# Last tile's maxima from stacked queries, subtracted by products over 96 rows; bias rows issued by SyncE

### Which function is being tuned?

```python
q = (xq @ Wq + bq).reshape(B, Lq, nh, dh)
kv = (xkv @ Wkv + bkv).reshape(B, Lkv, 2, nh, dh)
k, v = kv[:, :, 0], kv[:, :, 1]
scores = jnp.einsum('bqhd,bkhd->bhqk', q, k) / jnp.sqrt(jnp.float32(dh))
attn = jax.nn.softmax(scores, axis=-1)
out = jnp.einsum('bhqk,bkhd->bqhd', attn, v).reshape(B, Lq, H)
return x_q + (out @ Wp + bp)
```

### Which lines change?

- MROWS goes from 40 to 96: the table of maxima and the two tables that pick from it have 96 rows; rows beyond the 16 with maxima hold zeros on the maxima's side.
- The last tile's most products are single ones over the 96 rows of the stacked queries, as in the other tiles; copies of the keys and their eight transfers are gone.
- The four transfers of the first layer's bias rows are issued by SyncE, between unit loads 1 and 2, in place of ScalarE.
- Every slot and delay of the order tables is set anew.

```diff
-MROWS = 32 + HEADS // 2
+MROWS = STACK
...
-            return NMS[0:PAIRS, h, :], NMS[32:MROWS, h, :], PAIRS
+            return NMS[0:PAIRS, h, :], NMS[32:32 + PAIRS, h, :], PAIRS
...
                 unit_load(0)
                 unit_load(1)
+
+                sp.wait_ge(vector_bias1, upto(vector_bias1, ("bias1", 0), "b"))
+                for i, part in enumerate((BRH, BRL)):
+                    for b in range(BATCH):
+                        row = STACK + 2 + i
+                        sp.dma_start(raw(VWD[row:row + 1, b, :]), raw(part[:, :])).then_inc(bias_placed, 16)
                 unit_load(2)
...
-            def unstack(key):
-
-                sp.wait_ge(tensor_z, upto(tensor_z, ("z", LAST, NU - 1), "z"))
-                for dst, first in ((LKH, 0), (LKL, 64)):
-                    for r in range(GROUPS):
-                        sp.dma_start(raw(dst[32 * r:32 * r + 32, :, :, :]),
-                                     raw(KS[1][first:first + 32, 2 * r:2 * r + 2, :, :])).then_inc(last_keys_placed, 16)
...
                 t, u = key[1:]
                 c, s = divmod(u, NSUB)
                 b = t // TPB
-                if t == LAST:
-                    if u == 0:
-                        pe.wait_ge(last_keys_placed, 16 * 2 * GROUPS)
-                        pe.wait_ge(vector_query, upto(vector_query, ("query", LAST), "q1"))
-                elif s == 0 and c % 2 == 0:
+                if s == 0 and c % 2 == 0:
                     pe.wait_ge(pair_placed[c // 2], 16 * 3 * (t + 1))
...
-                bank = S[:, ring_of[key][0], 0:2 * CTX]
-                if t == LAST:
-                    r, f = divmod(c, 2)
-                    rows, columns = slice(32 * r, 32 * r + 32), slice(P * s, P * s + P)
-                    keys_high, keys_low = (k[rows, f, :, :].rearrange("p j n -> p (j n)") for k in (LKH, LKL))
-                    exact(bank, (QH[rows, f, columns], QL[rows, f, columns]), (keys_high, keys_low), True, True).then_inc(tensor_most, 1)
-                else:
-                    mm(bank, QS[0:STACK, c, P * s:P * s + P],
-                       KS[b][0:STACK, c, :, :].rearrange("p j n -> p (j n)"), start=True, stop=True).then_inc(tensor_most, 1)
+                mm(S[:, ring_of[key][0], 0:2 * CTX], stack_of(t)[0:STACK, c, P * s:P * s + P],
+                   KS[b][0:STACK, c, :, :].rearrange("p j n -> p (j n)"), start=True, stop=True).then_inc(tensor_most, 1)
```

More of the change, by code:

```diff
@@ L250 @@
     "tensor": {
-        "norm": 1.3, "qx": 0.4, "prob": 0.86, "keyx": 0.3, "qx_last": 0.6,
+        "norm": 1, "qx": 0.37, "prob": 1.4, "keyx": -0.1, "qx_last": 0.04,
     },
     "scalar": {
-        "cv": -3.8, "ck": -0.1, "fold": 0, "vw": 0.5, "vt": 0.29, "w2": 0.57, "keyx": 0.6, "norm": 1.7, "att": 0.5,
-        "logit": 1.61, "z": 0.51, "h": 0.3, "gate": 0.4, "qx": 0.4, "query": -0, "row": 1.16, "score": -0.06,
-        "out": 0.3, "xhat_last": -0.1, "qx_last": 0.4, "query_last": 0.2, "row_last": -0.9, "score_last": 0.1,
@@ L257 @@
-        "raw_last": -0.2, "out_last": 0.7,
+        "cv": -3.6, "ck": 0, "fold": 0.2, "vw": 0.5, "vt": 0.5, "w2": 0.4, "keyx": 0.2, "norm": 1.7, "att": 1.05,
+        "logit": 1.5, "z": 0.8, "h": 0.16, "gate": 0.5, "qx": 0.4, "query": 0.2, "row": 0.2, "score": 0.23,
+        "out": 1.1, "xhat_last": -0.6, "qx_last": 0.2, "query_last": 0.2, "row_last": 0.5, "score_last": 0.4,
+        "raw_last": -0.1, "out_last": 3.7,
     },
     "vector": {
-        "fold": -0.7, "vw": 0.64, "vt": 0.52, "w2": 0.52, "att": 0.1, "route": 0.3, "logit": 1.5, "z": 1.03,
@@ L261 @@
[L261 to L264, removed]
+        "fold": -0.1, "vw": 0.6, "vt": 0.33, "w2": 0.99, "att": 0.1, "route": 0.5, "logit": 1.6, "z": 1, "evac": 0.4,
+        "query": 0.7, "most": 0.4, "row": 0.3, "proj": 3, "last": -1.4, "key": 0.54, "mod": 0.1, "bq": -0, "cb": 0.6,
@@ L265 @@
+        "res_last": -1.5, "qn_last": -0.9, "shift_last": -1.6, "qlow_last": 0.9, "query_last": 2.2, "most_last": 0.6,
+        "row_last": 1.4, "proj_last": -5.4, "dup_last": 1.3, "sums_last": -1, "out_last": 0.7, "outl_last": -0.2,
     },
     "gpsimd": {
-        "h": 0.6, "ln": 0.8, "qn": -0.2, "low": 1, "keyn": 1.4, "split": 1.9,
+        "h": 0.1, "ln": 0, "qn": 0.2, "low": 0.63, "keyn": 0.9, "split": -0.3,
     },
     "sync": {
-        "query": 10.5, "row": -4.5, "proj": -3.6, "last": 0.5, "key": -0.2, "place": 10.8, "query_last": 6.1,
@@ L271 @@
-        "row_last": -1.7, "stack_last": -2.6,
+        "query": 8.8, "row": -1.9, "proj": 0.5, "last": -0.9, "key": -1.9, "place": 13.3, "query_last": 2,
+        "row_last": -3.8, "stack_last": 2.1,
     },
@@ L280 @@
 PLAN = {
[L281 to L287, removed]
+    "dup": (37.1, 47.6), "za": -0.55, "step": 1.99, "z": 0.4, "h": 1.7, "p": 3.33, "again": -22.9, "vw": -69,
+    "ln": 0.3, "norm": 2.9, "low": 6.5, "att": 7.8, "prob": 9.2, "route": 12.6, "logit": 15.4, "res": 17.6,
+    "qn": 18.5, "shift": 18.5, "xhat": 19.5, "qx": 19.6, "qlow": 19.7, "query": 20.56,
+    "most": (22.09, 22.36, 24.24, 25.05, 25.63, 26.36, 27.41, 27.72), "row": (29.1, 40),
+    "stack": (15.2, 19.8, 20.3, 23.4), "score": (31.8, 32, 32.1, 33.7, 34, 34.4, 34.4, 34.5, 34.7, 35.5, 35.6, 35.6),
+    "value": (33.9, 34.9, 36, 36.3), "raw": (35.2, 36.7), "sum": (36.6, 36.9), "sums": (37.7, 56.4),
+    "out": (38.9, 61), "outl": (43.2, 95.3), "proj": 44.2, "last": (18.3, 64.4), "reload": 58.6, "init": 6.8,
 }
@@ L291 @@
     0: {
-        "most": (21.97, 22.93, 23.44, 24.8, 25.52, 26.91, 27.34, 28.59), "res": 17.4, "qn": 17.5, "qx": 18.4,
-        "outl": (43, 97.7),
+        "qlow": 19.5, "xhat": 18.5, "qn": 17.5, "most": (21.9, 22.93, 23.4, 24.47, 26.55, 27.09, 27.44, 28.4),
+        "qx": 18.4, "res": 17.1,
     },
     1: {
-        "row": (28.9, 39.6), "z": 0.6,
+        "z": 0.62,
     },
     2: {
-        "most": (21.91, 22.05, 23.48, 25.2, 25.55, 26.54, 27.45, 28.1),
+        "norm": 1.7,
     },
     3: {
-        "vw": 0.59,
+        "norm": 1.7, "vw": 0.9, "again": -6.1,
@@ L303 @@
     },
     5: {
-        "most": (22.19, 22.37, 23.84, 25.21, 26.15, 27.21, 27.62, 28.43),
+        "value": (33.8, 34.8, 35.8, 36),
     },
     6: {
[L308 to L311, removed]
-    },
@@ L313 @@
-    7: {
[L314 to L318, removed]
+        "proj": 48.3, "row": (28.8, 37.2), "most": (21.92, 22.02, 24.83, 25.98, 26.72, 27, 27.39, 27.48),
@@ new lines @@
+        "value": (31.72, 31.74, 34.05, 34.63), "raw": (33.6, 35.1),
+        "score": (30.6, 30.68, 30.78, 31.37, 31.38, 31.64, 31.95, 31.97, 32.01, 32.32, 32.68, 33.47),
+    },
+    7: {
+        "qn": 17.6, "query": 17.64, "qlow": 17.2, "qx": 17.34, "out": (26.2, 33.5), "last": (46.5, 46.6),
+        "sums": (26.7, 32.4), "za": -0.3,
+        "score": (21.4, 21.9, 22.3, 22.4, 22.5, 22.7, 23.6, 23.6, 23.8, 23.8, 24, 24.2), "row": (20.44, 21.05),
+        "step": 1.96, "xhat": 17.54, "raw": (23.7, 26.6), "outl": (35.2, 35.4),
+        "most": (19.3, 19.9, 20, 20.1, 20.1, 20.1, 20.4, 20.6), "value": (23, 23.3, 24.6, 24.7), "dup": (24, 30.1),
@@ L321 @@
 SETUP = {
[L322 to L326, removed]
+    "vw": (1.55, 2.68, 3.57, 4.12, 5.52, 7.95, 8.66), "vt": (0.81, 2.05, 2.94, 3.93, 6.81, 9.16, 10.73),
+    "unit": (0.1, 2.37, 3.46, 4.37, 5.66, 8.97, 10.96), "w2": (6.73, 10.06, 10.97, 12.92, 14.58, 18), "norm": -0,
+    "low": 1.74, "att": 2.1, "prob": 2.58, "route": 3.5, "logit": 7, "cb": 4, "bq": 13.2, "split": (11, 15.6),
+    "keyn": (10.5, 12), "keyx": (12.9, 14.2), "key": (13.8, 17.8), "mod": (9.1, 9.8, 10.5, 11.2), "ck": 11.5,
+    "fold": (0.5, 12.32), "late": (-3.3, 11.9), "ln": -2, "silu": -1.9, "group": 0.8, "gsplit": 4.2, "setup2": -18.2,
     "bias1": -8.1,
-    "fill": (120.07, 120.22, 120.24, 120.66, 121.14, 121.3, 122.04, 127.49, 127.92, 128.2, 128.92, 129.37, 129.68, 131.25),
-    "sel": 115.5, "unstack": 112.2, "bias2": (33.8, 37),
+    "fill": (119.8, 119.82, 120.22, 120.55, 120.57, 121.61, 121.81, 127.12, 127.74, 129.14, 129.31, 130.58, 130.82, 131.92),
+    "sel": 115, "bias2": (29.8, 31.9),
 }
@@ L367, in schedule @@
             place(SETUP[name][i], (name, i))
-    for name in ("sel", "unstack"):
-        place(SETUP[name], (name, 0))
+    place(SETUP["sel"], ("sel", 0))
     for i in range(2):
@@ L614, in build @@
         assert spare <= experts_at + 4 * 2 * (NU - 1) * D
-        LKH, LKL, after = run(weights_at + 2 * 4 * KC * ZCOLS, [
-            ("last_keys_high", [P, KC, 2, CTX], F32R), ("last_keys_low", [P, KC, 2, CTX], F32R)])
-        assert after <= weights_at + 2 * 4 * KC * ZCOLS + 4 * ZCOLS
         NMS, SELT, SELB, after = run(weights_at + 2 * 4 * KC * ZCOLS + 4 * ZCOLS, [
@@ L696, in build @@
         maxima_placed = sem("maxima_placed")
-        last_keys_placed = sem("last_keys_placed")
         stored = sem("stored")
@@ L911, in reload @@
                 sp.dma_start(X[:, t % SLOTS, :, :], tokens_of(a["x"], t + SLOTS)).then_inc(x_loaded[t % SLOTS], 16)
```

(6 more changed lines are left out.)

### Where does the old version spend its time?

One profiled execution on the slowest core, in us unless ns is written; L12 is line 12 of the kernel. 1 busy time (PEld: TensorE's weight loads), 2 busy tenths in 40 slices (PEclk: granted clock), 3 DMA queues, 4 the chain that ended last, 5 costly groups with the idle time before them and its releaser, 6 DMA issues.

```text
span 462.1 us, 9615 instructions
## 1 busy us (share of the span) xinstructions
PE 448.3 (97%) x3629; PEld 396.5 (86%) x3629; DVE 292.1 (63%) x748; ACT 225.7 (49%) x487; POOL 169.7 (37%) x181
## 2 busy tenths in 40 slices
PE   7889999999999999999999999999999998899997
PEld 6578899999998899889989998999899887795556
DVE  1684537754754984589549945975599379355236
ACT  2775644254377446644573466527633743432241
POOL 5355456343441471145414722473432243001000
PEclk9999999999999999999999999999999999875569
DMA  8587212222001301240002001100200022030001
GB/s 311 176 298 261 78 62 59 59 57 53 18 4 23 94 24 35 58 117 1 28 17 76 1 28 38 33 0 27 58 13 4 25 69 57 4 85 7 0 1 45
DMA packets 16517, 27.80 MB, mean 60 GB/s; under 512 B 3736, under 2 KB 8536, under 8 KB 16344
## 3 DMA queue, kind: packets, MB, share of 16 engines
q1 hardware_dynamic: 15832, 27.16, 20.0%
q10 hardware_dynamic: 640, 0.04, 0.1%
HBM read 15.94 MB, written 2.10 MB: 39 GB/s over the span
## 4 chain that ended last, share of the span: by engine, by line
PE 81%; DVE 10%; ACT 4%; issue 2%; DMA 1%; ACTq 1%; SPq 0%
PE hidden_banks L1677 7%; PE hidden_banks L1679 7%; PE hidden_banks L1678 7%; PE token_bank L1677 5%; PE score_banks L2050 5%; PE score_banks L1684 5%; PE token_bank L1678 5%; PE token_bank L1679 5%; PE value_bank L2073 4%; PE score_banks L2020 4%; PE value_bank L2076 3%; PE score_banks L2055 2%; PE score_banks L2052 2%; PE hidden_banks L1902 2%; PE value_bank L1684 2%
## 5 line engine op out<-in xcount | busy, mean ns | idle before, releaser
L1609 POOL TENSOR_TENSOR hidden_low<-hidden,hidden_high 128x512 fp32r<-128x512 f32 x56 | 72.6, 1296 | 134.0 <-ACT hidden_high L1073 133.9
L1133 ACT ACTIVATE exp_ring<-score_banks 128x512 f32<-128x512 f32 x96 | 53.6, 599 | 45.9 <-PE score_banks L2050 28.8
L1464 DVE TENSOR_REDUCE head_maxima<-score_banks 128x2 f32<-128x308 f32 x128 | 54.8, 472 | 17.3 <-PE score_banks L2020 11.4
L1677 PE MATMUL hidden_banks<-normed_high,hidden_w_high 128*128 128x256 f32 x224 | 64.5, 288 | 0.0
L1678 PE MATMUL hidden_banks<-normed_high,hidden_w_low 128*128 128x256 f32 x224 | 62.5, 279 | 0.0
L1679 PE MATMUL hidden_banks<-normed_low,hidden_w_high 128*128 128x256 f32 x224 | 62.4, 279 | 0.0
L1065 ACT ACTIVATE hidden<-hidden_banks 128x512 f32<-128x512 f32 x56 | 33.4, 597 | 50.3 <-PE hidden_banks L1902 50.2
L1677 PE MATMUL token_bank<-expert_out_high,hidden_high 128*128 128x256 f32 x192 | 55.3, 288 | 1.0 <-issue 0.7
L1073 ACT CAST hidden_high<-hidden 128x512 fp32r<-128x512 f32 x56 | 34.7, 620 | 42.2 <-DVE hidden L1381 40.1
L1678 PE MATMUL token_bank<-expert_out_high,hidden_low 128*128 128x256 f32 x192 | 53.5, 279 | 0.0
L1679 PE MATMUL token_bank<-expert_out_low,hidden_high 128*128 128x256 f32 x192 | 53.5, 278 | 0.0
(11 more groups left out here) (291 smaller groups left out, 1132.8 us busy)
## 6 DMA issues: line engine op xcount, KB each, us to landing
unit_weights<-units SPq DMA_DIRECT2D x7, 768.0 KB, 5.3
query_stack<-queries_high SPq DMA_DIRECT2D x56, 64.0 KB, 2.0
tokens<-x SPq DMA_DIRECT2D x8, 256.0 KB, 4.3
query_stack<-queries_low SPq DMA_DIRECT2D x28, 64.0 KB, 2.0
w_slice<-units SPq DMA_DIRECT2D x7, 256.0 KB, 2.9
out<-tokens SPq DMA_DIRECT2D x7, 256.0 KB, 2.1
w_T<-folds SPq DMA_DIRECT2D x6, 256.0 KB, 5.1
pair_keys<-keys_high SPq DMA_DIRECT2D x16, 77.0 KB
```

The lines of the kernel that those rows point to most:

```text
L1133: nc.scalar.activation(E[:, w % ERING, :], S[:, ring_of[key][0], :], ACT.Exp).then_inc(scalar_score, 1)
L1464: v.tensor_reduce(MX[:, s, first:first + step + 1:step], S[:, ring_of[key][0], 0:2 * CTX].rearrange("p (j n) -> p j n", j=2), AX.X, ALU.ma ...
L1609: nc.gpsimd.tensor_tensor(SL[:, ring(t, u), :], TB[:, ring(t, u), :], raw(SH[:, ring(t, u), :]), ALU.subtract).then_inc(gpsimd_h, 1)
L1677: mm(out_, lh, rh, start=start, stop=False, skip_group_check=skip)
```

### How fast was the old version?

| | |
|---|---|
| time, median of 3 runs | 466.98 us (463.16 to 467.07) |
| profiled execution | 464.27 us, its span 462.1 us |
| TensorE, VectorE, ScalarE, GpSimd busy | 97%, 63%, 49%, 37% |
| granted clock, mean | 0.956 |
| most products of the last tile (with a value group of the tile before among them) | 407.35 to 419.8 us |
| score and value products of the last tile | 422.4 to 451.5 us |
| one group of 16 value products at half clock | 1.01 + 0.85 us |

### What was predicted before the run?

TensorE was taken to bound the kernel in the last tile, without a gap from 422.4 to 451.5 us, mostly at half clock. Score products, value groups and trouble summed to 467 - 15 - 1 + 1 = 452 us, range 446 to 459.

### Did it help?

The kernel now needs 5.6% less time.

| | before | after |
|---|---|---|
| median | 467.02 us (463.16 to 467.68, 4 runs) | 439.37 us (438.87 to 442.07, 4 runs) |
| span of the profiled execution | 462.1 us | 437.3 us |
| mean granted clock in it | 0.956 | 1.00 |
| end of the last tile's low queries | 407.25 us | 403.49 us |
| most products of the last tile | 407.35 to 419.8 us | 406.90 to 414.2 us |

The ratio to the kernel before is 0.9436, 95% interval 0.9372 to 0.95: faster by 27.6 us. The predicted 452 us and its range (446 to 459) are too high. In what follows one execution, of 469.36 us, of the kernel with 40 rows, stacked queries and old tables was in the chip's slower state and is left out of that kernel's ratio.

The account below looks back on a forecast made before the run.

Parts of the forecast that it names:

- The distance between starts of neighbouring products: Last tile's score and maxima products: 0.51 us pitch drops to about 0.24 us at half clock, 0.12 at full.
- The clock: Last tile's score stage: half clock with TensorE busy throughout is a sign of the few rows in use.
- the 15 us between the two: Last tile's twelve steps of four products: 24.5 us before, counted as 9.5 us after, so 15 us go.
- The four value groups: Last tile, 1.86 us each before: perhaps 1 to 2 us more gained if the clock returns; 1 us booked.
- 16 us for the rows: Last tile in the sum: 15 us off the score products and 1 us off the value groups.
- Stacked maxima: Last tile's most products: groups wait for three transfers, end near 419.5 us; no loss, but the clock falls in gaps.
- The order tables: Reordered tables and the four bias transfers on SyncE among the unit loads: 1 us of trouble added.
- The rival that was named: Last tile: 0.51 us pitch has another cause and stays, products idle 4 us for queries: 471 us; slower by over 1% 0.02.

### Why was the prediction wrong: the distance between products was read rightly, the order tables and the value groups were mis-sized?

The main cause of the measured gain is the height of the second product of each score pair. In the last tile every product of 96 rows that makes scores is followed by one that subtracts the maxima, which had 40 rows before. With 96 rows instead of 40 for the maxima, and nothing else changed, the kernel took 447.16 us, 19.9 us less than the 467.1 us before; the whole change took 439.37 us. With 40 rows put back in the changed kernel it took 457.29 us. The second cause is the new order tables: with the old ones the changed kernel took 448.04 us, 8.7 us more. The forecast was 452 us.

1. **The distance between starts of neighbouring products: right.** The step read the 0.51 us between starts as the price of going between operands that fill different parts of the array. With 40 rows it was 0.31 us at full clock and 0.51 at half; with 96 or with 72 it was 0.12 and 0.21. So going from 96 to 40 rows and back cost 0.19 us a product at full clock and 0.30 at half. That is the length of a weight load (0.19 and 0.29 us). With 96 or 72 rows each load started one product early and was hidden; with 40 it started together with its own product. The Trainium skill, in "TensorEngine Tiling (Array Packing)", Key Properties, states: "Changing tiling mode (not just tile) drains the TensorE"; its Tiling Modes list modes of 128, 64 and 32 rows. If 40 rows run in a 64-row mode and 72 rows in the 128-row one, the two runs agree; in which mode a product ran, no trace here shows.

2. **The clock: right in direction, too small in size.** The step took the half clock, with TensorE busy, as a sign of the few rows in use. In the changed kernel with 40 rows the clock was full when the score stage began and fell within 3 us without a gap; with 96 rows it stayed full. Whether it falls for the few rows or for the changes between 96 and 40 was not separated for these pairs. The step counted 24.5 us for the 48 score products before and 9.5 us after. They took 22.3 us, as the clock came back for a while (12 of them were 0.31 us apart), and 6.9 us, waits and one projection group of 0.5 us included. So the 15 us between the two came out (15.4), but with its terms 2.2 and 2.6 us too high, which is luck. The four value groups were booked at 1 us, "perhaps 1 to 2"; they went from 6.8 to 3.8 us, so this term was 2 us too small. The sum held 16 us for the rows; the median of the kernel with the rows alone is 19.9 us lower. In its profiled execution the score and value stage took 11.4 us, 17.7 less than before, and some 1.3 us more lie ahead of the last queries, where the clock had fallen in the execution of the kernel before. The Trainium skill's "TensorE: Matmul & The Clock Gate", Part 1, tells of the clock by how busy the engine has been. In the trace before, TensorE had no gap from 428 to 432 us and the granted clock was 0.50, so busy time as the trace counts it doesn't tell the clock here.

3. **Stacked maxima: no loss and no gain, right on the old tables.** The step said that the transfers would eat what the fewer products save, and that the clock would fall in the gaps. With the old order it did just that: TensorE waited 3.23 us, the clock was 0.50 from 412 to 416 us, and the kernel took 448.04 us against 447.16 us with the rows alone. With the new order the transfers started at 403.52 us instead of 407.28, and the clock stayed at 1.00, so there the step doesn't hold.

4. **The order tables: the failed step.** The new order tables, together with the four bias transfers on SyncE, were put down as 1 us of trouble. With everything else the same, old tables took 448.04 us and new ones 439.37 us, 8.7 us less; with 40 rows it was 464.38 against 457.29 us, 7.1 us less. That, 9.7 us off, is most of the 12.6 us by which the forecast missed; 3.9 us are the size in point 2, and 1 us the other way is noise, the stacking or the bias transfers. The 8.7 us are the worth of the tables in a kernel with stacked queries; with the three 32-row products they were not run, so how far they pay only because the queries are stacked is open. In the profiled executions (444.4 and 437.3 us) the 7.1 us between old and new tables lie so: 1.2 us before the transpose of tile 6's maxima (390.57 against 389.34 us), 1.4 us from there to the end of the last low queries (406.12, 403.49), 3.5 us from there to the second transpose of the last maxima (421.52, 415.38), 1.0 us behind it. The first of these is no more than scatter: with the same new tables the transpose came at 388.7 and 391.1 us in the executions with 40 and with 72 rows. In the third stretch two value groups of tile 6 took 1.86 us each on the old tables and 1.00 on the new, because the clock held; and a store of 0.69 us no longer stands among the query transfers.

What of the tables does it isn't settled. That TensorE's query products stood behind 2.7 us of other work is not it: moved ahead alone, they waited 2.26 us for their inputs and the kernel took 446.84 us. The traces show that ScalarE does one exponential instead of three between the normalized tokens and the query inputs, and two instead of three ahead of those; that this brings the queries forward is argued, not tried. So it is known what the step was worth and where in the trace it lies, and which entries of the tables bring it stays open.

The rival that was named (471 us, if the 0.51 us between starts had another cause and TensorE idled for the queries) came true by half: TensorE did idle on the old tables, but the distance between starts fell to 0.12 us.

### What carries over to other kernels?

- Look at the distance between starts of neighbouring matmuls, not at their durations. Where two kinds take turns and the distance is well over that of the same columns elsewhere in the trace, compare their rows; if one has 40 and the other 96, filling up the smaller with zero rows cost no time here and gave 16 to 20 us of 467. Look too at where the weight loads start: one product early they are hidden, with their own product they are paid for.
- A busy TensorE isn't a full-speed one. Read the granted clock of the stage beside its busy share, and ask which products ran as it fell.
- New order tables are a change of their own: run the change on the old tables too, or their part stays unknown. Here they were worth 7 to 9 us, and the stacked queries without them gave nothing (448.04 against 447.16 us).
- With TensorE's score stage down from 29.1 to 10.7 us, what ends the kernel is VectorE's sums and outputs, from 416.67 to 432.2 us. More speed on TensorE in that stage would now be worth little; this is an estimate from the chain, not a run.

### What did the runs show of the hardware that was not expected?

- The clock fell with TensorE busy without a gap, twice on products of few rows. In the kernel with the rows alone it fell on 32-row products that followed each other 0.14 us apart (0.76 as the mean of 408 to 412 us, 0.50 from 412 us). With 40 rows on the new tables it fell on 40-row products in turn with 96-row ones, from 1.00 to 0.50 between 416 and 420 us. It rose again on pairs of 96 and 96 rows and on pairs of 96 and 72. Few rows aren't the only thing it falls on: with 72 rows it also fell near 415.4 us, while 96-row most products ran, with 0.35 us of gaps in the 4 us from 412 us.
- The cost of changing between 96 and 40 rows isn't a fixed number of TensorE's cycles: 0.19 us a product at full clock, 0.30 us at half. It is as long as the weight load, which starts one product early among 96 and 72 rows (and among 32-row products), and only with its own product between 96 and 40.
- Three products of 32 rows (0.30 us each at full clock, latency included) against one of 96 (0.30 us too): the saved two thirds of TensorE's work gave nothing on the old tables. The chain there ran through the transfers of the queries, about 0.63 us each to issue, up to 411.93 us, then through VectorE's maxima and products at half clock.
